# Second attention of a vision tower: block transpositions on VectorE in place of products and sums over identity matrices

### Which function is being tuned?

```python
def proj(W, b):
    y = jnp.einsum('nse,fe->nsf', x, W) + b
    return y.reshape(n, s, h, d).transpose(0, 2, 1, 3)     # h = 16 heads, d = 16
Q = proj(Wq, bq)
K = proj(Wk, bk)
V = proj(Wv, bv)
scores = jnp.einsum('nqhd,nkhd->nhqk', Q, K) * scale       # q and k run over heads, h over tokens
attn = jax.nn.softmax(scores, axis=-1)
out = jnp.einsum('nhql,nlhd->nqhd', attn, V)
out = out.reshape(n, s, e)                                 # (head, token, dim) read as rows of 256
return jnp.einsum('nse,fe->nsf', out, Wo) + bo
```

### What does the change do?

Every token now stands once. x is written into `x_pad`, four groups of 32 partitions, in each 9 pairs of tokens (one token of each image) and 14 empty places. q, k and v are projected for 128 partitions (v with 16 empty columns behind each head's 16). VectorE transposes them in 32 x 32 blocks, so that dims come to lie on partitions. TensorE forms the scores of a pair in a 32 x 32 block (36 matmuls of 16 rows); a block holds products between two queries' and keys' heads of both tokens, and a mask keeps a token's own. After softmax the probabilities are transposed in blocks, 36 matmuls form P V and write each result straight to its place among the flat rows, ScalarE copies these in two pieces, and the output projection has four blocks of 128 rows (half of them zeros) in place of two.

```diff
-            project(k_first, x_first, "l1_qkv", 3 * D, slice(D, 2 * D), start=False).then_inc(heads_full, 1)
-            for r, f in halves:
-                last = project(q_first[r], x_first[:, :, r], "l1_qkv", 3 * D, f, start=False)
...
-            for k in range(C):
-                for r, f in quarters:
-                    nc.tensor.matmul(q_rest_bank[r], x_rest[:, k, r], weight("l1_qkv", k, 3 * D, f),
...
-            pe.wait_ge(dve_products, 1)
-            sum_products(score_sums)
...
-            project(v_rest, x_rest, "l1_qkv", 3 * D, slice(2 * D, 3 * D), start=False).then_inc(heads_full, 1)
+            for j in range(2):
+                project(heads_bank[j], x_pad, "l1_qkv", 3 * D, slice(D * j, D * (j + 1)), start=False).then_inc(heads_full, 1)
+            v_heads = f_bank[2][:].rearrange("p (g e) -> p g e", e=BLOCK)[:, :, 0:HD]
...
+            pe.wait_ge(heads_t, 2)
+            for n in range(PAIRS):
+                for r in range(GROUPS):
+                    dims = slice(BLOCK * r, BLOCK * r + HD)
+                    last = nc.tensor.matmul(pair_scores[quadrant(r), quadrant(n)], q_t[dims, quadrant(n)],
+                                            k_t[dims, quadrant(n)], start=True, stop=True)
+            last.then_inc(heads_scored, 1)
+
             add_bias(total, "l1_out_b")
             add_residual(total, h[:])
-            stay_warm(a_bank[0], "heads")
-            pe.wait_ge(dve_products, 2)
-            sum_products(value_sums)
...
-            for n in range(SUMMED - 1, -1, -1):
-                last = mix(n)
-            last.then_inc(mix_full, 1)
-            stay_warm(f_bank[1], "back")
+            stay_warm(f_bank[0], "probs")
+            pe.wait_ge(heads_t, 4)
+            for n in range(PAIRS):
+                for r in range(GROUPS):
+                    places = flat_out[quadrant(r), 0:GROUPS * T].rearrange("p (i m) -> p i m", i=IMG)
+                    last = nc.tensor.matmul(places.rearrange("p i (h n) -> p h n i", n=PAIRS)[:, :, n],
+                                            v_pairs[quadrant(r), quadrant(n)],
+                                            p_t[quadrant(r), quadrant(n)].rearrange("p (h i) -> p h i", i=IMG),
+                                            start=True, stop=True)
+            last.then_inc(heads_summed, 1)
+            stay_warm(f_bank[0], "heads")
             wait_weight("l1_out")
-            pe.wait_ge(mix_ready, 1)
-            project(total, xt, "l1_out", D, slice(0, D), start=False).then_inc(sum_full, 1)
+            for k in range(GROUPS):
+                pe.wait_ge(flat_ready, k // 2 + 1)
+                last = nc.tensor.matmul(total, o_flat[:, k], weight("l1_out", k, D, slice(0, D)), start=False, stop=k == GROUPS - 1)
+            last.then_inc(sum_full, 1)
...
+            for n, (bank, t_heads) in enumerate(((a_bank[0], q_t), (f_bank[1], k_t))):
+                dve.wait_ge(heads_full, n + 1)
+                v.transpose(by_pairs(t_heads), doubled(bank[:, 0:D])).then_inc(heads_t, 1)
             dve.wait_ge(heads_full, 3)
+            step(v.transpose(by_pairs(v_t), f_bank[2][:].rearrange("p (h n t) -> p h n t", h=HEADS, t=2)))
+            dve.wait_ge(heads_scored, 1)
+            s4 = pair_scores.rearrange("p (n h t) -> p n h t", h=HEADS, t=2)
+            step(v.tensor_scalar(even_scores, s4[:, :, :, 0], kc[:, K_OWN:K_OWN + 1], None, ALU.mult))
+            step(v.scalar_tensor_tensor(shifted, s4[:, :, :, 1], kc[:, K_OWN + 1:K_OWN + 2], even_scores, ALU.mult, ALU.add))
+            step(v.tensor_reduce(row_max, shifted, AX.X, ALU.max))
+            v.tensor_tensor(shifted, shifted, row_max.unsqueeze(2).to_broadcast([P, PAIRS, HEADS]), ALU.subtract
+                            ).then_inc(heads_in, 1)
+            v.transpose(v_pairs, v_t[:, 0:PAIRS * BLOCK]).then_inc(heads_t, 1)
             dve.wait_ge(heads_exp, 1)
...
+            step(v.tensor_reduce(row_sum, p_exp, AX.X, ALU.add))
+            step(v.reciprocal(row_sum, row_sum))
+            step(v.tensor_tensor(own_share, row_sum.unsqueeze(2).to_broadcast([P, PAIRS, 2]),
+                                 kc[:, K_OWN:K_SHAPE].unsqueeze(1).to_broadcast([P, PAIRS, 2]), ALU.mult))
+            step(v.tensor_tensor(p_own, p_exp.unsqueeze(3).to_broadcast([P, PAIRS, HEADS, 2]),
+                                 own_share.unsqueeze(2).to_broadcast([P, PAIRS, HEADS, 2]), ALU.mult))
+            v.transpose(p_t, p_own.rearrange("p n h t -> p (n h t)")).then_inc(heads_t, 1)
```

More of the change, by code:

```diff
@@ L38 @@
 PADDED = TOK + ROW
+BLOCK = 32
 HC = P // HD
@@ L50 @@
 UP_GROUPS = [(e, min(PER_BANK, MOE - e)) for e in range(0, MOE, PER_BANK)]
-WARM = {"load": 11, "part0": 5, "part1": 3, "norm0": 1, "y": 4, "norm1": 9, "norm2": 9, "norm3": 6, "scores": 1, "heads": 5, "rest": 1, "back": 2,
+WARM = {"load": 11, "part0": 5, "part1": 3, "norm0": 1, "y": 4, "norm1": 9, "norm2": 9, "norm3": 6, "probs": 9, "heads": 2,
         "norm4": 8}
@@ L72, in bias_columns @@
     return out, at
-ROWS = {"tok_b2": D, "l0_qkv_b": 3 * D, "l0_out_b": D, "l0_b2": D, "l1_qkv_b": 3 * D, "l1_out_b": D,
+ROWS = {"tok_b2": D, "l0_qkv_b": 3 * D, "l0_out_b": D, "l0_b2": D, "l1_qk_b": 2 * D, "l1_v_b": HEADS * BLOCK, "l1_out_b": D,
         "gate_b": EXPERTS}
@@ L94, in weight_pieces @@
     pieces += [(f"moe_down{g}", n * D) for g, (_, n) in enumerate(UP_GROUPS)]
-    pieces += [("l1_qkv", C * 3 * D), ("mix_at", MIX_COLUMNS), ("l1_out", C * D)]
+    pieces += [("l1_qkv", C * 3 * D), ("l1_out", GROUPS * D)]
     for e in range(EXPERTS):
@@ L109, in weight_pieces @@
     return source, place, at, held
+GROUPS = P // BLOCK
+SPAN = T // GROUPS
+PAIRS = SPAN // 2
 HALF = HEADS // 2
[L115 to L125, removed]
 K_IDENT = 0
@@ L132 @@
 K_FIRST = K_IMAGE + IMG
-K_ROLE = K_FIRST + ROUTED
-K_GROUP = K_ROLE + HEADS // 4
-K_SHAPE = K_GROUP + GROUP
+K_OWN = K_FIRST + ROUTED
+K_SHAPE = K_OWN + 2
 def shape_constants():
@@ L148, in shape_constants @@
     k[:, K_IMAGE:K_FIRST] = p[:, None] // TOK == np.arange(IMG)[None]
-    k[:, K_FIRST:K_ROLE] = np.arange(ROUTED)[None] != 0
-    k[:, K_ROLE:K_GROUP] = p[:, None] // REST % (HEADS // 4) == np.arange(HEADS // 4)[None]
-    k[:, K_GROUP:K_SHAPE] = p[:, None] % GROUP == np.arange(GROUP)[None]
-    return k
[L155 to L166, removed]
+    k[:, K_FIRST:K_OWN] = np.arange(ROUTED)[None] != 0
+    own = p[:, None] % 2 == np.arange(2)[None]
+    k[:, K_OWN:K_SHAPE] = own
+    return k
 def build_tower(nc, patches, weights, biases, rows, residuals, router, gate, be2, constants, out):
@@ L242, in build_tower @@
         taken[0] = 0
[L243 to L254, removed]
+        q_t, k_t, v_t = (part(P, HEADS * BLOCK) for _ in range(3))
+        v_pairs, p_t = (part(P, PAIRS * BLOCK) for _ in range(2))
+        p_own = part(P, PAIRS, HEADS, 2)
+        even_scores, shifted, p_exp = (part(P, PAIRS, HEADS) for _ in range(3))
+        row_max, row_sum = (part(P, PAIRS) for _ in range(2))
+        own_share = part(P, PAIRS, 2)
+        o_flat = part(P, GROUPS, T)
+        x_pad = sb("x_pad", [P, C, P])
         taken[0] = 0
@@ L299, in build_tower @@
         v_copies = late_part(IMG, D, partitions=STACK * TOK)
-        k_sb = late_part(HEADS, HD, partitions=P)
-        v_sb = late_part(HD, HEADS, partitions=P)
         qt = sb("qt", [P, EXPERTS, C, PADDED])
@@ L337, in build_tower @@
         shared_full, routed_full, routed_summed = sem("shared_full"), sem("routed_full"), sem("routed_summed")
[L339 to L345, removed]
+        x_pad_zero, heads_full, heads_t, heads_scored = (
+            sem(n) for n in ("x_pad_zero", "heads_full", "heads_t", "heads_scored"))
+        heads_in, heads_exp, heads_summed, heads_out = (
+            sem(n) for n in ("heads_in", "heads_exp", "heads_summed", "heads_out"))
+        flat_ready = sem("flat_ready")
         stacked, pads_zero, x_ob_ready = sem("stacked"), sem("pads_zero"), sem("x_ob_ready")
@@ L418, in more, with spread, by_groups, quadrant @@
                 self.eng.wait_ge(s, self.n[s.name])
[L421 to L425, removed]
+        pair_scores = a_bank[3][:, 0:PAIRS * BLOCK]
+        flat_out = a_bank[4]
+        flat_by_place = flat_out[:, 0:GROUPS * T].rearrange("p (s j) -> p j s", j=GROUPS)
+        def spread(o):
+            return o.rearrange("p (r n i) -> p r n i", r=GROUPS, i=IMG)[:, :, 0:PAIRS]
+        def by_groups(o):
+            return o.rearrange("p (i n r) -> p r n i", r=GROUPS, i=IMG)
+        def quadrant(n):
+            return slice(BLOCK * n, BLOCK * (n + 1))
         rstd_of_norm = [1, 3, 4, 5, 6]
@@ L492, in _ @@
             pool.wait_ge(half_set, 1)
+            nc.gpsimd.memset(x_pad[:], 0.0).then_inc(x_pad_zero, 1)
             for pad in (qt, on):
@@ L504, in _ @@
                 root()
[L506 to L515, removed]
+            pool.wait_ge(heads_full, 2)
             pool.wait_ge(residual_dma, 16 * 5)
@@ L767, in _ @@
             pe.wait_ge(routed_summed, ROUTED - 4)
```

(166 more changed lines are left out.)

### What did one profiled run look like?

How to read it: one execution, slowest core, us unless ns; L and a number is a source line. 1 busy time by engine, 2 the same in 40 slices (tenths; PEclk the granted TensorE clock), 3 DMA queues, 4 the chain that set the end, 5 groups by cost and what they waited for, 6 DMA issues and landing times.

```text
span 134.0 us, 3170 instructions; the slowest of 8 cores (133.4 to 134.1 us)
## 1 busy us (share of the span) xinstructions
PE 123.9 (92%) x1229; PEld 109.8 (82%) x1229; DVE 71.5 (53%) x195; ACT 44.2 (33%) x122; POOL 30.5 (23%) x47
## 2 busy tenths in 40 slices
PE   6999688999999999799999899979999999999970
PEld 6997466899889998579889779748889899998960
DVE  0003472600573557558682857879758686651522
ACT  3001821365361114211000125264446356525310
POOL 8301300100100000141910810033144017226201
PEclk9999999999999999999999999999999999999997
DMA  3999999999999999999999741297000100000000
GB/s 67 231 252 280 333 302 311 325 324 323 317 329 329 306 268 218 242 270 407 326 276 314 290 179 37 84 301 306 27 0 18 53 2 5 0 0 5 0 0 22
DMA packets 7583, 25.72 MB, mean 192 GB/s; under 512 B 1365, under 2 KB 2601, under 8 KB 6289
## 3 DMA queue, kind: packets, MB, share of 16 engines
q1 hardware_dynamic: 7280, 25.25, 60.9%
q10 hardware_dynamic: 290, 0.28, 0.7%
HBM read 24.79 MB, written 0.07 MB: 186 GB/s over the span
## 4 chain that ended last, share of the span: by engine, by line
PE 76%; DVE 10%; issue 6%; POOL 3%; ACT 2%; POOLq 0%; DVEq 0%; ACTq 0%
PE f_bank L576 10%; PE f_bank L992 7%; PE f_bank L1017 7%; PE a_bank L563 4%; PE f_bank L722 4%; PE f_bank L563 4%; POOL rstd L484 3%; PE a_bank L745 3%; PE a_bank L686 3%; PE a_bank L968 3%; DVE h L1411 2%; PE s_bank L745 2%; PE a_bank L604 2%; PE s_bank L920 2%; PE f_bank L675 2%
## 5 line engine op out<-in xcount | busy, mean ns | idle before, releaser
L484 POOL TENSOR_TENSOR rstd<-var_eps,minus_half 72x1 f32<-72x1 f32 x14 | 8.4, 603 | 87.6 <-DVE var_eps L1304 79.1
L992 PE MATMUL f_bank<-x,w 128*128 128x72 f32 x128 | 21.5, 260 | 0.2 <-ACT x L1235 0.2
L992 PEld LDWEIGHTS f_bank<-x,w 128*128 128x128 f32 x128 | 19.0, 191 | 1.4 <-issue 0.8
L576 PE MATMUL f_bank<-zeros 128*128 128x128 f32 x118 | 17.9, 308 | 1.1 <-DVE zeros L1339 1.1
L576 PEld LDWEIGHTS f_bank<-zeros 128*128 128x128 f32 x118 | 16.5, 218 | 2.0 <-DVE zeros L1339 1.1
L1017 PE MATMUL f_bank<-w,hid 128*72 128x128 f32 x96 | 17.6, 274 | 0.0
L1247 ACT ACTIVATE hid<-f_bank,bias 128x72 f32<-128x72 f32 x32 | 10.2, 319 | 14.7 <-PE f_bank L992 14.5
L722 PE MATMUL f_bank<-xt,w 128*128 128x72 f32 x72 | 11.4, 258 | 0.0
L722 PEld LDWEIGHTS f_bank<-xt,w 128*128 128x128 f32 x72 | 10.2, 191 | 0.0
L1302 DVE BATCH_NORM_STATS2 stats<-a_bank 72x6 f32<-72x256 f32 x4 | 1.7, 428 | 15.9 <-PE a_bank L686 7.4
L1017 PEld LDWEIGHTS f_bank<-w,hid 128*72 128x72 f32 x96 | 10.1, 145 | 0.0
(11 more groups left out here) (241 smaller groups left out, 251.8 us busy)
## 6 DMA issues: line engine op xcount, KB each, us to landing
w<-in_weights SPq DMA_DIRECT2D x10, 1024.0 KB, 20.9
w<-in_weights SPq DMA_DIRECT2D x6, 768.0 KB, 22.2
w<-in_weights SPq DMA_DIRECT2D x8, 512.0 KB, 18.2
w<-in_weights SPq DMA_DIRECT2D x12, 256.0 KB, 16.5
w<-in_residuals SPq DMA_DIRECT2D x5, 288.0 KB
w<-w SPq DMA_DIRECT2D x18, 36.0 KB
scratch<-in_patches ACTq DMA_DIRECT2D x1, 216.0 KB, 5.2
kc<-in_constants SPq DMA_DIRECT2D x1, 211.0 KB, 10.0
```

Source lines behind the costliest of these rows:

```text
L484: nc.gpsimd.tensor_tensor(rstd[:, n:n + 1], var_eps[:, n:n + 1], minus_half[:], ALU.pow).then_inc(rstd_ready, 1)
L576: nc.tensor.matmul(o[:, 0:P], zeros[:], zeros[:], start=True, stop=True)
L992: product = nc.tensor.matmul(up_place(j), weight(f"e{e}_up", k, FF, slice(P * j, P * (j + 1))), x1[:, k], start=k == 0, stop=k == C - 1)
```

### How long did it take before?

| | before |
|---|---|
| time, median of 3 runs | 136.6 us (136.55 to 136.97) |
| the profiled execution's own time | 136.43 us |
| its span on the slowest core (all cores) | 134.1 us (133.4 to 134.1) |
| TensorE busy | 123.9 us, 92% |
| VectorE busy | 71.5 us, 53% |
| ScalarE / GpSimd busy | 44.2 us / 30.5 us |
| chain that ended last | TensorE 76%, VectorE 10%, issue 6% |
| the stretch 56 to 73 us, the second attention | TensorE busy in nearly all of it, granted clock 1.00 |

### Did it help?

Run time went down by 1.6%.

The changed kernel took 134.78 us (median of 4, 134.33 to 134.95) against 136.78 us (136.55 to 137.21): a ratio of 0.984, 95% interval 0.982 to 0.986. It is 2.0 us faster; 2.4 had been forecast. Executions in which one half of the cores ends over 1% later at a lower clock, or which take over 1.5% longer than the fastest of their kernel, stay out of every ratio: two of the four with twelve calls of zeros before P V, three of the four with four calls, one of the four of the 131.55 us kernel.

The account below looks back on a forecast made before the run. The prediction took the kernel as one serial chain, its second attention nearly all on TensorE; priced terms gave 13.1 us, 13.6 with missed handovers, against 16.0, so 2.4 us less: 134.2 us, 8 times in 10 between 133.4 and 135.6.

Parts of the forecast that it names:

- That the stretch is one chain whose gain reaches the end: Second attention, first projection to output projection's end, 16.0 us: one serial chain; each microsecond saved there is saved at the end.
- A block transposition costs what any other VectorE pass costs: VectorE in the attention: block transpositions priced like other passes, about 0.69 us for 512 elements, 0.45 for 288.
- the sum-to-transposition piece: After the exponential: sum, reciprocal, share, masked probabilities and their transposition, together 1.8 us.
- from the scores to the exponential: Between the scores and the exponential: four VectorE passes with handovers, 1.4 us.
- the piece between P V and the output projection: ScalarE's first copy after P V, before the output projection: 0.35 us.
- The 36 matmuls of a turn are 72 instructions, at about 30 ns 2.2 us: Scores and P V: each turn 2.2 us, priced from small matmul instructions that came every 26 to 38 ns.
- 0.5 for handovers that I missed: Allowance on the attention's new chain for missed handovers, raising 13.1 us to 13.6.
- The strongest rival of the forecast: Both turns: quadrant matmuls don't overlap, cost some 60 ns each, turns 8.6 us, kernel about 138.4; chance of slower 0.07.
- The forecast had put GpSimd at nothing here: In the attention: GpSimd and the weights' stream were not what ended waits, so no cost was given them.

Follow-up runs that it names:

- the execution of 134.17 us: Changed kernel with 4 instead of 9 calls on zeros before P V and 5 small matmuls at the start; 134.17 us profiled, 136.06 to 136.41 in three others, no ratio.

### Why was the prediction right, and why by cancelling errors?

The forecast was 134.2 us, from a chain through the attention, from its first projection to the end of its output projection (below: the stretch), of 13.6 us in place of 16.0. The time was 134.8 us. Direction, size and range hold, and most terms were measured nearly as written. Three were not, and they nearly cancel: the two turns of 36 small matmuls, one for the scores and one for P V (probabilities times v), were together priced 2.8 us too dear, and a stop inside one of them and a halved clock, which had no term, cost 3.8 us on the slowest core against an allowance of 0.5. So the time was right in part by luck. On the slowest core the stretch took 14.5 us, 1.5 less than before, not 2.4, and the two profiled executions (136.43 and 134.86 us) differ by as much, 1.6 us.

- **That the stretch is one chain whose gain reaches the end: right.** With 192 empty matmul instructions in earlier waits, which removed the stop and the clock drop, the stretch took 10.7 us against 16.0, 5.3 us less, and the kernel 131.55 us against 136.72, 5.2 us less.
- **A block transposition costs what any other VectorE pass costs: right.** 512 elements took 0.72 us (0.69 forecast), 288 took 0.47 to 0.48 (0.45). A plain product over 288 elements took 0.46. The projections (1.10, then 0.86 us), the sum-to-transposition piece (1.8) and the output projection of four blocks at full clock (1.76 to 1.77, forecast 1.8) came as priced. Two pieces were somewhat longer: from the scores to the exponential 1.64 us for 1.4, and the piece between P V and the output projection, filled by zeros, 0.64 for 0.35.
- **"The 36 matmuls of a turn are 72 instructions, at about 30 ns 2.2 us": mis-sized.** A turn took 0.82 us, 11 ns for each of its 72 matmul instructions (passes; an f32 matmul has two). The price came from rows whose neighbours share rows of the array or alternate between two halves; here four quadrants alternate. With only the loops exchanged, so that neighbours share a quadrant, each turn took 2.16 us and the kernel 135.69 us, ratio 0.993: most of the gain gone. The forecast's 30 ns is exactly that order's price. The Trainium skill, "TensorE: Matmul & The Clock Gate", Part 3, says that tiles of 32 x 32 run at the same time, and that weight loads overlap matmuls in flight only when their row groups differ; the trace agrees, with 11 ns against 30.
- **"0.5 for handovers that I missed": far too little.** What was missed is not a handover. TensorE stopped for 0.7 to 1.5 us inside the turn of P V, behind pass 71, on seven of eight cores. The place is fixed by the count of instructions ahead of it: with 12 more it lay 6 passes earlier, with other instructions ahead of P V but the same count it stood behind pass 71 again, with about 190 more it was gone. A packet of the instruction queue ended 1.3 to 1.6 us before each restart, and on the eighth core, whose P V began 1.6 us after its packet's end, there was no stop. So TensorE waited for its own program. The Trainium skill, "Runtime: NRT & Kernel Launch", section "Instruction fetch mechanics", says that the program arrives in blocks of 16 KiB, 256 instructions, fetched ahead, at a cost that is mostly hidden. The trace agrees on the size, with 10 packets and 0.16 MB on that queue, and here one was not hidden. A likely reason is that the 288 instructions of the two turns (passes and weight loads) went through in 1.6 us: with the same instructions grouped by quadrant, in 4.3 us, there was no stop.
- **The clock: not in the forecast at all.** On four cores the granted clock went from 1.00 to 0.50 (2.4 to 1.2 GHz) between 65.7 and 67.6 us, for 3.4 us or more; the output projection took 3.41 in place of 1.76 us on the slowest. The kernel's time is that of the slowest core, so it had to pay whenever one core dropped. On three of the four TensorE had idled 0.8 us, run small matmuls for 0.8 and stood still for 0.8 to 1.5 before it; on the fourth it had idled 2.5 us and had no stop. Three other cores stood still for 1.2 to 1.4 us and kept 1.00, so the stop's length alone doesn't decide it. The Trainium skill, "TensorE: Matmul & The Clock Gate", Part 1, says that the chip sets this clock by how busy TensorE has recently been. The runs agree in so far as cores with a mean clock under 0.99 went from 11 of 32 to none when the stop was removed; but in the kernel with 100 small passes at its start the clock halved behind 3.5 us in which the profile shows TensorE busy without a break.

The main cause of the outcome: the attention's own chain got 5.3 us shorter (16.0 to 10.7), and on the slowest core 3.8 us of that were given back, 1.44 to the wait for instructions and 0.24 to the last pass, which ran by itself behind it (0.80 and 0.26 us for the two parts of the turn, 0.82 for an unbroken one), 2.15 to the halved clock (1.64 in the output projection, 0.5 in the zeros before it). That the stop and the halved clock go when the stream is shifted is shown: with 192 empty instructions in waits between 12 and 23 us both losses vanished, and the kernel took 131.55 us, ratio 0.961.

Two points stay open. The 0.8 us wait before P V does not lower the clock by itself: it is there in all eight cores of the 131.55 us kernel, none of which dropped. Whether a longer one does isn't shown: with 1.9 us four of eight cores dropped in the execution of 134.17 us, as before, but 21 of 24 had a mean clock under 0.99 in the three of 136.06 to 136.41 us, which can't be compared. Nor is it settled which mix of idle time and small matmuls is enough. And it was not tried whether the packet comes late because the weights fill the DMA engines (97% in that window), or merely because it was asked for late.

The strongest rival of the forecast, that matmuls in different quadrants don't overlap and cost 60 ns, is refuted in both halves: a pass costs 11 ns where neighbours use different quadrants, and 30 where they share one.

### What carries over to other kernels?

Many small matmuls are cheap only in an order in which neighbours use different quadrants of the array: 36 f32 matmuls took 0.82 us so, and 2.16 us grouped by quadrant; take the price from rows with the same order. Once they are cheap, count instructions: where hundreds go through in a few us (here 288 in two turns of 0.8), look for "issue" in the chain inside a group that waits for nothing, and shift the stream by some instructions placed in an earlier wait (here 3.2 us). And read the spans of all cores: where cores end 3.6 us apart with different mean clocks, the clock fell on some of them, which the chain of a core at full clock doesn't show.

### What did the runs show that was not expected?

- **The wait for instructions.** 0.7 to 1.5 us in P V (up to 2.3 us with 12 instructions more ahead of it), where the chain of the kernel before has no such stop in the attention.
- **A low clock behind small matmuls without a break.** With 100 passes of 32 x 32 on zeros in one quadrant at the start, 3.5 us with no idle time, the granted clock of core 2 fell behind them from 1.00 to a mean of 0.57 in the window from 8 to 12 us; with larger matmuls in their place it reads 1.00 there. On the four slowest cores of that kernel the passes took 5.54 us and the eight projections behind them 1.98 us in place of 1.01, with a granted clock that reads 1.00: there the durations say more than that column.
- **VectorE behind GpSimd.** On one core of the changed kernel the subtraction ahead of the exponential took 2.04 us in place of 0.31. Its timeline (core 2, after):

```profile
60.22 2.35 POOL L490 TENSOR_TENSOR w<-w 72x1024 f32<-72x1024 f32 x1 [5.62 <-DMA w<-in_residuals]
60.35 0.30 DVE L1361 TENSOR_REDUCE scratch<-scratch 128x9 f32<-128x144 f32 x1
60.69 2.04 DVE L1362 TENSOR_TENSOR scratch<-scratch 128x144 f32<-128x144 f32 x1
```

  GpSimd's addition of two biases had been held up by its data and ended at 62.57, the subtraction at 62.73 us. VectorE's reduction, with one source, ran beside it unharmed. On two cores of the 131.55 us kernel the same pair cost 0.3 and 0.7 us, which are the two longer stretches there. The forecast had put GpSimd at nothing here; on these three cores it was not. The Trainium skill, "SBUF — State Buffer", section "SBUF: two separate sides", says that a VectorE operation with two SBUF inputs and a GpSimd operation that reads SBUF lock one pair of ports, and that the loser waits for the whole instruction; the three cores agree. It wasn't tested by a run of its own.
